# Moving three pieces of work inside a hand-ordered attention and expert kernel: a normalisation step, a weight split, and the transposes of the last two bodies

## The chip, the cores and the metric

The kernel runs on one core of one Trainium2 chip. The metric is the device time of one execution in microseconds (us), the median of several runs. The engines are named as in the profile: PE (TensorE, matrix products), PEld (its weight loads), DVE (VectorE), ACT (ScalarE), POOL (GpSimd) and SP (SyncE, which here only issues DMAs).

## The reference

```python
tok = einsum('bnd,de->bne', patches(x), W) + b            # 32 images, 36 patches of 768 values
h   = layernorm(concat([cls, tok]) + pos) * gamma + beta  # 37 rows of 256
h   = concat([h, txt])                                    # + 32 text rows: 69 rows
a   = layernorm(h)                                        # the front norm
q, k, v = a @ Wq, a @ Wk, a @ Wv                          # 16 heads of 64
p   = softmax(q @ k.T / 8 + position_bias)
h   = h + (p @ v) @ Wo
f   = layernorm(h)                                        # the back norm
w   = softmax of the two largest of f @ gate_w            # 8 experts
out = h + sum over the two experts e: w[e] * (silu(f @ Wu[e]) * (f @ Wv[e])) @ Wo[e]
```

Everything is float32. Large products run as three products of rounded parts: high with high, low with high, high with low.

## The kernel before, in words

The 32 images form 8 groups of 4, so a group has 276 columns (4 times 69 rows). The kernel is a software pipeline written out by hand. It runs "bodies" b = -1 to 7, and a body has four rounds r = 0 to 3. In body b the attention of group b runs, group b + 1 is prepared (token product, front norm), and group b - 1 goes through the back norm and the experts. A round handles two "pairs" (a pair is two heads): PE computes the scores of the two pairs of the next round, then the contexts (probabilities times values) of the two pairs of this round, and then a list of dense products, which `round_jobs` (L62) gives in three parts. Between the parts PE transposes the probabilities of the two pairs ahead (`probs_transposed`, L608), one pair ahead of the second part and one ahead of the third. Here they are called the first and the second transposes of a round.

A pair of scores goes through this chain: PE scores (L601), DVE adds the bias and takes the maximum (L1195, L1200), POOL subtracts the maximum (L1428), ACT takes the exponential (L799), DVE sums and inverts (L1209, L1211), POOL multiplies by the inverse (L1434, `normal_probs`), PE transposes (L608), ACT copies the result to `PT` (L809), and PE computes the context in the next round (L619). ACT and DVE then split the context in a high part (L804) and a low part (L947, the helper `lo_part`).

Each engine runs its own list strictly in order, and the lists meet only at semaphores. The dense products and the contexts share four PSUM banks in turn, in the order of the table `ORDER`; a job starts on PE when the engine that reads the job four places earlier has emptied that bank (`taken`).

The back norm of a group (`back_stats`, `shift_of`, `rows_back`) is made in round 0: DVE takes mean and variance, POOL raises the variance to the power -0.5 (`power("back", ...)`, L1409), DVE makes the shift (L1137), and DVE and ACT write the normalised rows `xn`, which PE transposes (job `xb`, L514). In bodies 0 and 1 these transposes stand in round 1, from body 2 on at the end of round 0. The job `logit` (L553), which follows in round 1, waits until DVE has written the low part of `xb`.

From token tile 5 on, the token product uses split weights (`Wtok_parts`). Tile 5 is multiplied in round 3 of body 2. The weights are split in two halves of 128 by 768: ACT writes the high part (L938), DVE the low part (L947). The names `woa` and `wob` are the two halves of the output projection, `q`, `k`, `vT` the projections, `vback` the transposed values, `xf` the transposed front rows whose parts are `XT_hi` and `XT_lo`.

Of the kernel before, what the change touches and what calls it, by code (L numbers as in the profile page):

```python
# [52 lines left out]
def two(kind, m):  # L53

    return [(kind, m // ROUNDS, m % ROUNDS * 2 + i) for i in range(2)] if 0 <= m < ALL_ROUNDS else []


def both(kind, g, *which):
    return [(kind, g, i) for i in which]


def round_jobs(b, r):  # L62


    m = ROUNDS * b + r
    f, a, k = b + 1, b, b - 1
    qk = list(zip(two("q", m + 2), two("k", m + 2))) or [(), ()]
    qk0, qk1 = (list(j) for j in qk)
    v, vback = two("vT", m + 1), two("vback", m + 1)
    tok = [("tok", b + 3, 0)] if b + 3 < XTILES else []  # L70
    up = [both("u", k, i) + both("v", k, i) for i in range(FT)]
    xf = both("xf", f, 0, 1) if f > 0 else []
    wT = both("wT", k, 0) if k < LAST else []
    woa, wob = (both(kind, a, 0, 1) for kind in ("woa", "wob"))
    if r == 0:
        parts = (qk0 + both("aback", k, 0, 1) + qk1 + v + both("down", k - 1, 0), vback + both("down", k - 1, 1),
                 (both("xb", k, 0, 1) if k else []) + both("yback", k - 1, 0, 1))
    elif r == 1 and k < 0:
        parts = (qk0 + qk1 + v + tok, vback, [])
    elif r == 1 and k == 0:  # L80
        parts = (qk0 + both("xb", k, 0, 1) + qk1 + both("logit", k, 0) + up[0] + up[1] + v, vback + up[2][:1], up[2][1:])
    elif r == 1:
        parts = (qk0 + both("logit", k, 0) + up[0] + qk1 + up[1] + v, vback + up[2][:1], up[2][1:])
    elif r == 2 and b < 0:
        parts = (qk0 + qk1, [], [])
    elif r == 2 and k < 0:
        parts = (v + woa[:1] + xf + woa[1:], qk0 + qk1, vback)
    elif r == 2 and b < LAST:
        parts = (v + wT + up[3] + xf + (woa if tok else woa[:1]), qk0 + qk1, vback)
    elif r == 2:  # L90
        parts = (v + wT + up[3] + vback + woa, [], [])
    elif b < 0:
        parts = (qk0 + v + qk1 + tok, vback, [])
    elif b == 0:
        parts = (qk0 + v + qk1 + wob[:1], vback, wob[1:])
    elif tok or b == LAST:
        parts = (qk0 + tok + v + qk1, vback + wob[:1], wob[1:])
    else:
        parts = (qk0 + v + qk1 + woa[1:], vback + wob[:1], wob[1:])
    return [[j for j in part if j[0] == "tok" or 0 <= j[1] < GROUPS] for part in parts]  # L100
# [57 lines left out]
def build(nc, xp, txt, wtok, btok, cls, pos, posx, gamma, beta, wqkv, wo, table, gatew, wup, wdown, onehot, h0, spread, out):  # L158
    with ExitStack() as ctx:
        def sb(name, shape, dt=F32):  # L160
            return ctx.enter_context(nc.sbuf_tensor(name, shape, dt))
# [66 lines left out]
        wT = sb("wT", [P, COLS], F32R)  # L228
# [46 lines left out]
        x_hi_ready, x_split, Wtok_hi, Wtok_split = map(sem, ("x_hi_ready", "x_split", "Wtok_hi", "Wtok_split"))  # L275
# [461 lines left out]
        def _(act):  # L737
# [136 lines left out]
            for b in BODIES:  # L874
                back, front = 0 <= b - 1 < GROUPS, 0 < b + 1 < GROUPS
                for r in ROUNDS_OF[b]:
                    m = ROUNDS * b + r
                    first, between, behind = round_jobs(b, r)
                    ahead = pairs_of(m + 1)
                    split = pieces_of.get((b, r), [])  # L880
                    early = b == 0 and r < 2 or (b, r) == (1, 0)
                    if early:
                        piece(split[0])
                    if front and r == 2:
                        rows_front(b + 1, b + 2)
                    for p in pairs_of(m):
                        context_high_part(p)
                    if b < 0 and r == 2:
                        piece(split[0])
                    if early:  # L890
                        exp(ahead[0])
                    for kind, g, i in first:
                        dense(kind, g, i)
                        place = kind, i % 2
                        if ahead and not early and place == (("vT", 1) if r == 2 else ("k", 0)):
                            exp(ahead[0])
                        if b < 0 and place == ("vT", 0):
                            piece(split[0])
                        if ahead and place == (("k", 0) if early else EXP_BEHIND[back][r]):
                            exp(ahead[1])  # L900
                            for i in split[1:] if early or b < 0 else split[:1]:
                                piece(i)
                            if back and r == 3:
                                high_part(b - 1, 0)
                        if back and r == 3 and place == ("vT", 1):
                            high_part(b - 1, 1)
                    if b >= 2 and r == 0:
                        rows_back(b - 1, (0, 1)).then_inc(ln_out["back"], 1)
                    if back and r == 1:
                        gate_exp(b - 1)  # L910
                    if back and r == 3:
                        if not ahead:
                            high_part(b - 1, 0)
                            high_part(b - 1, 1)
                        high_part(b - 1, 2)
                        high_part(b - 1, 3)
                    if ahead:
                        probs_moved(ahead[0])
                    for j in between:
                        dense(*j)  # L920
                    if b >= 0 and not early:
                        for i in split[1:]:
                            piece(i)
                    if ahead:
                        probs_moved(ahead[1])
                    for j in behind:
                        dense(*j)
                    if b < 0 and r == 2:
                        piece(split[1])
                    if b == 1 and r == 0:  # L930
                        rows_back(b - 1, (0, 1)).then_inc(ln_out["back"], 1)
                    if r == 0 and FIRST_SPLIT <= b + 3 < XTILES:
                        act.wait_ge(x_loaded[0], 16 * (b + 3))
                        act.wait_ge(dense_done, Job("tok", b + 2, 0).number + 1)
                        act.copy(x_parts[0][:], xt[0][:]).then_inc(x_hi_ready, 1)
                    if b == 1 and r in (2, 3):
                        half = slice(3 * (r - 2), 3 * (r - 2) + 3)
                        act.copy(Wtok_parts[0][:, half, :], Wtok[:, half, :]).then_inc(Wtok_hi, 1)  # L938
                    if (b, r) == (0, 3):
                        act.wait_ge(gate_const, 16)  # L940
                        act.copy(Wgate[:, :, 0, :], gate_f[:, :, :]).then_inc(gate_hi, 1)
# [3 lines left out]
        def _(dve):  # L945
# [318 lines left out]
            for b in BODIES:  # L1264
                back, front = 0 <= b - 1 < GROUPS, 0 < b + 1 < GROUPS
                tile = b + 3 < XTILES
                for r in ROUNDS_OF[b]:
# [95 lines left out]
                    if r == 3:  # L1363
# [27 lines left out]
                        if b >= 0:  # L1391
                            for i in split[1:]:
                                piece(i)
                            dense("wob", b, 1)
                    if b == 1 and r in (2, 3):
                        half = slice(3 * (r - 2), 3 * (r - 2) + 3)
                        dve.wait_ge(Wtok_hi, r - 1)
                        lo_part(Wtok_parts[1][:, half, :], Wtok[:, half, :], Wtok_parts[0][:, half, :]).then_inc(Wtok_split, 1)
                    if (b, r) == (0, 3):
                        dve.wait_ge(gate_hi, 1)  # L1400
# [4 lines left out]
        def _(pool):  # L1405
            def power(kind, g):
                t, n = ln[kind], P if kind == "front" else RT
                pool.wait_ge(ln_var[kind], g + 1)
                pool.tensor_tensor(t["rs"][0:n, :], t["ve"][0:n, :], minus_half[0:n, :], ALU.pow).then_inc(ln_rstd[kind], 1)  # L1409
# [21 lines left out]
            def normal_probs(m):  # L1431
                pr = prob[m % 2]
                pool.wait_ge(recip_ready, m + 1)
                pool.tensor_tensor(pr[:], pr[:], rc[m % 2][:].unsqueeze(2).to_broadcast((S, 2 * GB, S)),  # L1434
                                   ALU.mult).then_inc(probs_ready, 1)
# [40 lines left out]
            for b in BODIES:  # L1476
                back, front = 0 <= b - 1 < GROUPS, 0 < b + 1 < GROUPS
                tile = b + 3 < XTILES
                for r in ROUNDS_OF[b]:
# [9 lines left out]
                        power("front", b + 1)  # L1489
                    if ahead:  # L1490
                        normal_probs(ahead[0])
                    if back and r == 0:
                        power("back", b - 1)
                    if back and r == 1:
                        gating(b - 1, 0)
# [1 line left out]
                        low_part(b - 1, 0)  # L1497
                    if ahead:
                        normal_probs(ahead[1])
                    if back and r == 3:  # L1500
                        low_part(b - 1, 1)
                    if back and r == 1:
# [67 lines left out]
```

## Time and profile before

| | us |
|---|---|
| median of 3 runs | 500.92 |
| the three runs | 500.87, 500.92, 504.03 |
| the profiled execution | 504.12 |
| its span (first to last instruction) | 502.4 |
| PE busy | 487.6 (97%) |
| DVE busy | 365.6 (73%) |
| ACT busy | 292.2 (58%) |
| POOL busy | 233.6 (46%) |
| mean granted TensorE clock in the span | 0.991 of full speed |

PE is the engine to look at: the other three have room. A busy PE is not a PE at its peak, since the end of a matmul is modelled: a 128x276 product is shown with some 0.29 us but the next one starts 0.13 us later. So waits are best read from start to start. The profiled execution is one of the longer ones: it lies 3.20 us above the median of the three runs.

### The profile page before, as it was taken

To read this page: it belongs to the slowest core of one execution; us is meant where nothing else is said; L and a number is where in the kernel's file an instruction comes from. 1 tells how busy PE (TensorE), PEld (TensorE's weight loads), DVE (VectorE), ACT (ScalarE), POOL (GpSimd) and SP (SyncE) were. 2 spreads that over 40 slices of the span, in tenths; PEclk is the share of its full clock that TensorE was granted. 3 is DMA by queue.
4 is the path that set the end of the run, shared out by engine and by line. 5 is a ranking of instruction groups with operands and counts; after the bars stand their busy time and mean duration, and the time that the engine had idled before them with its cause. 6 is when DMAs were issued, how large, how long until landed. Compare 5 with 4: busy or idle time off the path is not lost.

```text
span 502.4 us, 13793 instructions
## 1 busy us (share of the span) xinstructions
PE 487.6 (97%) x5488; PEld 468.3 (93%) x5488; DVE 365.6 (73%) x813; ACT 292.2 (58%) x704; POOL 233.6 (46%) x240
## 2 busy tenths in 40 slices
PE   8999999899999999999999999999999999999995
PEld 6898899799999999999999999999999999999985
DVE  2777866858587986879577985879587885668573
ACT  3167567447656665566656665566655575656642
POOL 3356533434364553635464553636464454534522
PEclk9999999979999999999999999999999999999999
DMA  5445104100201120101201210101200101001100
GB/s 200 155 136 181 51 23 118 44 2 3 57 14 40 58 57 4 54 17 42 57 4 51 59 43 16 54 14 46 57 1 12 58 23 26 1 17 33 48 23 24
DMA packets 17005, 24.16 MB, mean 48 GB/s; under 512 B 1715, under 2 KB 13326, under 8 KB 16910
## 3 DMA queue, kind: packets, MB, share of 16 engines
q1 hardware_dynamic: 16696, 22.82, 16.0%
q8 instruction: 44, 0.72, 0.6%
q10 hardware_dynamic: 246, 0.46, 0.3%
q14 instruction: 19, 0.16, 0.1%
HBM read 19.74 MB, written 4.58 MB: 48 GB/s over the span
## 4 chain that ended last, share of the span: by engine, by line
PE 85%; DVE 5%; ACT 3%; POOL 3%; issue 2%; DVEq 0%; POOLq 0%; ACTq 0%
PE psD L479 18%; PE psD L481 16%; PE psD L480 16%; PE psD L619 7%; PE psP L601 7%; PE psP L608 6%; PE psD L529 5%; PE psD L505 3%; POOL prob L1434 1%; PE psD L625 1%; PE psD L589 1%; DVE prob L1195 1%; PE psD L510 1%; ACT V L762 1%; PE psD L555 1%
## 5 line engine op out<-in xcount | busy, mean ns | idle before, releaser
L1428 POOL TENSOR_TENSOR prob<-prob,mx 69x552 f32<-69x552 f32 x64 | 71.7, 1120 | 163.1 <-DVE mx L1200 163.1
L479 PE MATMUL psD<-XT_hi,Wqkv_hi 128*128 128x276 f32 x384 | 117.0, 305 | 0.2 <-DVE XT_lo L947 0.2
L481 PE MATMUL psD<-XT_hi,Wqkv_lo 128*128 128x276 f32 x384 | 112.2, 292 | 0.0
L480 PE MATMUL psD<-XT_lo,Wqkv_hi 128*128 128x276 f32 x384 | 111.4, 290 | 0.0
L1434 POOL TENSOR_TENSOR prob<-prob,rc 69x552 f32<-69x552 f32 x64 | 77.5, 1216 | 29.7 <-DVE rc L1211 29.5
L479 PEld LDWEIGHTS psD<-XT_hi,Wqkv_hi 128*128 128x128 f32 x384 | 72.8, 190 | 3.0 <-issue 0.4
L480 PEld LDWEIGHTS psD<-XT_lo,Wqkv_hi 128*128 128x128 f32 x384 | 73.0, 190 | 0.0
L481 PEld LDWEIGHTS psD<-XT_hi,Wqkv_lo 128*128 128x128 f32 x384 | 72.7, 189 | 0.0
L1195 DVE TENSOR_TENSOR prob<-psP,bias 69x552 f32<-69x552 f32 x64 | 46.2, 723 | 32.1 <-PE psP L601 31.8
L804 ACT CAST ctxT_hi<-psD 128x276 fp32r<-128x276 f32 x64 | 24.9, 389 | 46.0 <-PE psD L619 42.9
L1209 DVE TENSOR_REDUCE sm<-prob 69x8 f32<-69x552 f32 x64 | 45.6, 713 | 4.8 <-ACT prob L799 4.3
L1200 DVE TENSOR_REDUCE mx<-prob 69x8 f32<-69x552 f32 x64 | 46.4, 724 | 2.2
L799 ACT ACTIVATE prob<-prob 69x552 f32<-69x552 f32 x64 | 42.6, 665 | 9.0 <-POOL prob L1428 8.9
L809 ACT COPY PT<-psP 69x552 f32<-69x552 f32 x64 | 39.2, 615 | 11.2 <-PE psP L608 8.6
L608 PE MATMUL psP<-ident,prob 69*69 69x69 f32 x512 | 42.4, 226 | 3.1 <-POOL prob L1434 3.0
L608 PEld LDWEIGHTS psP<-ident,prob 69*69 69x69 f32 x512 | 40.6, 142 | 4.3 <-POOL prob L1434 4.1
L601 PE MATMUL psP<-K,Q 64*69 64x69 f32 x1024 | 40.7, 228 | 0.7 <-ACT PT L809 0.5
L601 PEld LDWEIGHTS psP<-K,Q 64*69 64x69 f32 x1024 | 35.6, 140 | 6.0 <-issue 5.1
L479 PE MATMUL psD<-XB_S,Wup_hi 128*128 128x276 f32 x128 | 39.5, 308 | 0.3 <-DVE XB_S L947 0.3
L619 PE MATMUL psD<-PT,V 69*64 69x69 f32 x1024 | 39.1, 229 | 0.3 <-ACT PT L809 0.3
L758 ACT COPY vT<-psD 128x276 f32<-128x276 f32 x64 | 24.5, 386 | 25.1 <-PE psD L481 25.0
L479 PE MATMUL psD<-ctxT_hi,Wo_hi 128*128 128x276 f32 x128 | 38.9, 304 | 0.0
(221 smaller groups left out, 1190.0 us busy)
## 6 DMA issues: line engine op xcount, KB each, us to landing
gate_rows<-spread SPq DMA_DIRECT2D x14, 276.0 KB, 4.3
xt<-xp SPq DMA_DIRECT2D x9, 384.0 KB, 4.1
out<-gate_rows SPq DMA_DIRECT2D x7, 276.0 KB
stage<-wqkv SPq DMA_DIRECT2D x5, 384.0 KB, 3.4
h_res<-h SPq DMA_DIRECT2D x4, 276.0 KB
xt<-h SPq DMA_DIRECT2D x4, 276.0 KB
pos_rows<-posx SPq DMA_DIRECT2D x8, 128.0 KB, 4.0
text<-txt SPq DMA_DIRECT2D x8, 128.0 KB, 4.3
```

Source lines behind the costliest of these rows:

```text
L479: pe.matmul(out_ap, w[0], x[0], start=first, stop=False)
L480: pe.matmul(out_ap, w[0], x[1], start=False, stop=False)
L481: return pe.matmul(out_ap, w[1], x[0], start=False, stop=last)
L601: mm = pe.matmul(pair_banks(m)[:, h, at], Q[m % 2][r, at], K[m % 2][r, at], start=True, stop=True)
L608: mm = pe.transpose(pair_banks(m)[:, h, S * b:S * b + S], prob[m % 2][:, GB * h + b, :], ident[0:S, 0:S])
L619: mm = pe.matmul(psD[r, job.bank, at], V[m % 2][:, b, r], PT[m % 2][:, h, at], start=True, stop=True)
L799: act.activation(pr[:], pr[:], ACT.Exp, scale=SCALE).then_inc(exp_done, 1)
L1195: dve.tensor_tensor(prob[m % 2][:].rearrange("p (h b) k -> p h b k", h=2), pair_banks(m)[:, :, 0:COLS].rearrange("p h (b k) -> p h b k", b ...
L1200: dve.tensor_reduce(mx[m % 2][:], prob[m % 2][:], AX.X, ALU.max).then_inc(max_ready, 1)
L1209: dve.tensor_reduce(sm[m % 2][:], prob[m % 2][:], AX.X, ALU.add).then_inc(sum_ready, 1)
L1428: pool.tensor_tensor(pr[:], pr[:], mx[m % 2][:].unsqueeze(2).to_broadcast((S, 2 * GB, S)), ALU.subtract).then_inc(shifted, 1)
L1434: pool.tensor_tensor(pr[:], pr[:], rc[m % 2][:].unsqueeze(2).to_broadcast((S, 2 * GB, S)), ALU.mult).then_inc(probs_ready, 1)
```

## The change

Three places change, and none adds or removes an instruction that computes.

1. On POOL, in round 0 of body 1, the power of the back norm moves behind the multiplication of the second pair by its inverse sums. Before, it stood between the two multiplications. From body 2 on it stays between them.
2. On ACT and DVE, the two halves of the token weights are split at the ends of rounds 1 and 2 of body 2. Before, this was at the ends of rounds 2 and 3 of body 1.
3. On PE, in round 2 of body 6 (and on ACT, whose list follows the same parts) the first transposes move behind the first two of the four query and key products. In round 2 of body 7, the second half of `woa` moves in between the two sets of transposes; before, they stood back to back behind it. The order of the jobs among themselves, and so their banks, stays.

```diff
@@ round_jobs
     elif r == 2 and k < 0:
         parts = (v + woa[:1] + xf + woa[1:], qk0 + qk1, vback)
+    elif r == 2 and tok:
+        parts = (v + wT + up[3] + xf + woa, qk0 + qk1, vback)
     elif r == 2 and b < LAST:
-        parts = (v + wT + up[3] + xf + (woa if tok else woa[:1]), qk0 + qk1, vback)
+        parts = (v + wT + up[3] + xf + woa[:1] + qk0, qk1, vback)
     elif r == 2:
-        parts = (v + wT + up[3] + vback + woa, [], [])
+        parts = (v + wT + up[3] + vback + woa[:1], woa[1:], [])
@@ scalar
-                    if b == 1 and r in (2, 3):
-                        half = slice(3 * (r - 2), 3 * (r - 2) + 3)
+                    if b == 2 and r in (1, 2):
+                        half = slice(3 * (r - 1), 3 * (r - 1) + 3)
                         act.copy(Wtok_parts[0][:, half, :], Wtok[:, half, :]).then_inc(Wtok_hi, 1)
@@ vector
-                    if b == 1 and r in (2, 3):
-                        half = slice(3 * (r - 2), 3 * (r - 2) + 3)
-                        dve.wait_ge(Wtok_hi, r - 1)
+                    if b == 2 and r in (1, 2):
+                        half = slice(3 * (r - 1), 3 * (r - 1) + 3)
+                        dve.wait_ge(Wtok_hi, r)
                         lo_part(Wtok_parts[1][:, half, :], Wtok[:, half, :], Wtok_parts[0][:, half, :]).then_inc(Wtok_split, 1)
@@ gpsimd
-                    if back and r == 0:
+                    if b >= 2 and r == 0:
                         power("back", b - 1)
@@
                     if ahead:
                         normal_probs(ahead[1])
+                    if (b, r) == (1, 0):
+                        power("back", b - 1)
```

The list of POOL in rounds 0 and 1 of body 1, before (`prob<-prob,mx` subtracts the maximum, `prob<-prob,rc` multiplies by the inverse sums, `rs_back` is the power of the back norm):

```order
L1428 TENSOR_TENSOR prob<-prob,mx 69x552 x2
L1434 TENSOR_TENSOR prob<-prob,rc 69x552
L1409 TENSOR_TENSOR rs_back<-ve_back,minus_half 92x3
L1434 TENSOR_TENSOR prob<-prob,rc 69x552
L1428 TENSOR_TENSOR prob<-prob,mx 69x552 x2
L1409 TENSOR_TENSOR rs_front<-ve_front,minus_half 128x3
```

and with the change (its lines are two further on):

```order
L1430 TENSOR_TENSOR prob<-prob,mx 69x552 x2
L1436 TENSOR_TENSOR prob<-prob,rc 69x552 x2
L1411 TENSOR_TENSOR rs_back<-ve_back,minus_half 92x3
L1430 TENSOR_TENSOR prob<-prob,mx 69x552 x2
L1411 TENSOR_TENSOR rs_front<-ve_front,minus_half 128x3
```

Both multiplications now come ahead of the power, which DVE's variance releases.

The list of DVE at the turn from round 1 to round 2 of body 2, with the change (`xn_text` is the last step of the front norm; behind the bias and the maximum of the first pair come the low parts of the two contexts):

```order
L1139 SCALAR_TENSOR_TENSOR nm_front<-mv_front,rs_front 128x3
L1149 TENSOR_SCALAR xn_text<-text,mv_front,rs_front 128x256
L949 TENSOR_TENSOR Wtok_parts_lo<-Wtok,Wtok_parts_hi 128x768
L1197 TENSOR_TENSOR prob<-psP,bias 69x552
L1202 TENSOR_REDUCE mx<-prob 69x8
L949 TENSOR_TENSOR ctxT_lo<-psD,ctxT_hi 128x276 x2
```

The third row is new at this place; before, the bias followed `xn_text` directly. The second half stands in the same way ahead of the bias of round 3, behind `x_parts_lo`.

The list of PE in round 2 of body 6, with the change, from the end of the first half of `woa` (`ctxT`) to the first transposes; the first query product is the one on `XT` and `Wqkv`:

```order
L482 MATMUL psD<-ctxT_lo,Wo_hi 128x276
L483 MATMUL psD<-ctxT_hi,Wo_lo 128x276
L481 MATMUL psD<-XT_hi,Wqkv_hi 128x276
L482 MATMUL psD<-XT_lo,Wqkv_hi 128x276
...
L483 MATMUL psD<-XT_hi,Wqkv_lo 128x276
L610 MATMUL psP<-ident,prob 69x69 x8
```

Twelve products on `XT` now stand ahead of the eight transposes; before, the transposes came directly behind the products on `ctxT`.

## Rows read from the trace of the kernel before

**Rows 1.** The page, part 4: the chain that ended last, by engine.

```profile
PE 85%; DVE 5%; ACT 3%; POOL 3%; issue 2%; DVEq 0%; POOLq 0%; ACTq 0%
```

**Rows 2.** Timeline of PE, body 1: start, duration, operation, [idle before, releaser].

```profile
99.57 0.72 PE L608 MATMUL psP<-ident,prob 69*69 69x69 f32 x8 [2.21 <-POOL prob L1434]
...
118.81 1.22 PE L601 MATMUL psP<-K,Q 64*69 64x69 f32 x32
```

**Rows 3.** Timeline of POOL, round 0 of body 1.

```profile
97.20 1.24 POOL L1409 TENSOR_TENSOR rs_back<-ve_back,minus_half 92x3 f32<-92x3 f32 x1 [2.24 <-DVE ve_back L1016]
98.41 1.10 POOL L1434 TENSOR_TENSOR prob<-prob,rc 69x552 f32<-69x552 f32 x1
```

**Rows 4.** Timeline of DVE, rounds 0 and 1 of body 1.

```profile
95.39 0.20 DVE L1211 RECIPROCAL rc<-sm 69x8 f32<-69x8 f32 x1
...
105.15 0.72 DVE L1195 TENSOR_TENSOR prob<-psP,bias 69x552 f32<-69x552 f32 x1
...
108.68 0.80 DVE L947 TENSOR_TENSOR XB_S<-psD,XB_S 128x276 fp32r<-128x276 f32 x2 [0.83 <-ACT XB_S L752]
```

**Rows 5.** A window of body 1: length; busy PE, PEld, DVE, ACT, POOL; PEclk, DMA share, GB/s.

```profile
100.20:107.10 6.90, 6.90 (x78) 6.48 (x77) 4.17 (x8) 2.77 (x6) 1.50 (x2) 0.53 0.01 2
```

**Rows 6.** Timeline of PE, body 0: second transposes, then contexts.

```profile
62.12 0.66 PE L608 MATMUL psP<-ident,prob 69*69 69x69 f32 x8
...
64.34 1.19 PE L619 MATMUL psD<-PT,V 69*64 69x69 f32 x32
```

**Rows 7.** Timeline of PE: first scores of five rounds, bodies 2 and 3, and contexts.

```profile
148.46 1.22 PE L601 MATMUL psP<-K,Q 64*69 64x69 f32 x32
162.56 1.22 PE L601 MATMUL psP<-K,Q 64*69 64x69 f32 x32
177.12 1.22 PE L601 MATMUL psP<-K,Q 64*69 64x69 f32 x32
178.27 1.19 PE L619 MATMUL psD<-PT,V 69*64 69x69 f32 x32
205.77 1.22 PE L601 MATMUL psP<-K,Q 64*69 64x69 f32 x32
219.61 1.22 PE L601 MATMUL psP<-K,Q 64*69 64x69 f32 x32
```

**Rows 8.** Timeline of DVE, start of round 2 of body 2.

```profile
179.44 0.94 DVE L947 TENSOR_TENSOR ctxT_lo<-psD,ctxT_hi 128x276 fp32r<-128x276 f32 x2
```

**Rows 9.** Timeline, turn from round 2 to 3 of body 1: ACT, DVE, PE.

```profile
133.98 0.84 ACT L938 CAST Wtok_parts_hi<-Wtok 128x768 fp32r<-128x768 f32 x1
...
134.86 0.96 DVE L947 TENSOR_TENSOR Wtok_parts_lo<-Wtok,Wtok_parts_hi 128x768 fp32r<-128x768 f32 x1 [5.49 <-ACT Wtok_parts_hi L938]
...
137.62 2.86 PE L505 MATMUL psD<-Wtok,xt 128*128 128x256 f32 x12 [0.27 <-DVE ctxT_lo L947]
```

**Rows 10.** Timeline, turn from round 1 to 2 of body 2: ACT, PE.

```profile
177.51 0.60 ACT L822 ACTIVATE xn_tok<-tokx,nm_front,rs_front 128x256 f32<-128x256 f32 x1
179.02 0.88 ACT L804 CAST ctxT_hi<-psD 128x276 fp32r<-128x276 f32 x2 [0.91 <-PE psD L619]
...
181.21 0.37 PE L479 MATMUL psD<-XB_S,Wup_hi 128*128 128x276 f32 x1
```

**Rows 11.** Timeline, round 2 of body 6: DVE, PE.

```profile
413.08 0.86 DVE L947 TENSOR_TENSOR XT_lo<-psD,XT_hi 128x144 fp32r<-128x144 f32 x4
...
413.57 0.72 PE L608 MATMUL psP<-ident,prob 69*69 69x69 f32 x8 [0.24 <-POOL prob L1434]
```

**Rows 12.** Timeline, round 2 of body 7: POOL, PE, ACT.

```profile
467.80 2.17 POOL L1434 TENSOR_TENSOR prob<-prob,rc 69x552 f32<-69x552 f32 x2 [1.29 <-DVE rc L1211]
...
470.28 1.16 PE L608 MATMUL psP<-ident,prob 69*69 69x69 f32 x16
471.73 1.22 PE L619 MATMUL psD<-PT,V 69*64 69x69 f32 x32 [0.30 <-ACT PT L809]
...
470.98 1.13 ACT L809 COPY PT<-psP 69x552 f32<-69x552 f32 x2
```

## The prediction

> **What bounds the kernel now.** I read the chain of waits first: 85% of it is PE, so PE's issue sets the end and only what makes PE wait or run slowly is worth time [rows 1]. Then the timeline of PE. The reader is to see one large gap: in body 1 the second transposes of round 0 start at 99.57, after 2.21 us in which PE waited for POOL [rows 2]. POOL's timeline says why: the product that PE waits for started only at 98.41, behind the power of the back norm, which ran 1.24 us and had itself waited for DVE's variance until 97.20 [rows 3]. The inverse sums that this product needs were done at 95.59 (95.39 + 0.20) [rows 4]. The table of windows gives a second price: right behind that gap the granted clock is 0.53 for 6.9 us, which is the lower of the two levels, 1.2 GHz instead of 2.4 [rows 5]. PE had stood idle those 2.21 us before it fell. Elsewhere PE waits little: 0.27 us for a bank in round 3 of body 1 [rows 9], 0.24 us for POOL in body 6 [rows 11], 0.30 us for ACT in body 7 [rows 12]. These are the places that the change touches.
>
> **Edit 1, the power on POOL.** Nothing is added. The second product can start at some 95.67 (inverse sums at 95.59 plus the 0.08 us that a releaser takes) and ends 1.10 later, at 96.77. PE is free at 99.57 - 2.21 = 97.36, so it no longer waits. The power now stands behind that product, but it still waits for the variance until 97.20, when POOL has been free for 0.4 us: it is not late, and neither are DVE and ACT behind it, which make the rows for `xb`. So 2.21 us go in round 0.
>
> How much does round 1 keep? From second transposes to contexts an undisturbed stage needs 64.34 - 62.12 = 2.22 us [rows 6], so the contexts start at 97.36 + 2.22 = 99.58. The same round in body 2 lasts 177.12 - 162.56 = 14.56 us from scores to scores, of which 178.27 - 177.12 = 1.15 lie ahead of the contexts [rows 7], so 13.41 behind them. Body 1 has the six `xb` transposes there in addition, an estimated 0.5 (eight transposes are shown with 0.66 [rows 6]). At the full clock DVE becomes late in one place: the low parts of `xb`, for which `logit` waits. DVE starts on the contexts 179.44 - 178.27 = 1.17 us behind PE [rows 7, 8], needs 0.85 for two low parts (0.94 shown, less the overlap), then from the second bias to the end of the front norm 108.68 - 0.83 - 105.15 = 2.70, then 0.80 [rows 4, 8]: 5.5 us behind the contexts, and with 0.1 for the release 5.6. PE would be there after 1.2 for the contexts, 24 query and key products at 0.13, and 0.5: 4.8. So 0.8 us are given back. Round 2 then starts at 99.58 + 13.41 + 0.5 + 0.8 = 114.3 instead of 118.81 [rows 2]: **4.5 us earlier** in the profiled execution, 2.2 from the wait and 2.3 from the clock (3.1 if nothing were given back).
>
> The Trainium skill ("TensorE: Matmul & The Clock Gate", Terms) prices a low clock as its duration times the share of pulses lost. By that it costs 6.9 x 0.5 = 3.45 us here, and the profiled execution would come to 504.12 - 2.21 - 3.45 + 0.3 (the other edits, below) = 498.8. The rows of the round give less, since DVE cannot follow at once; either time lies in the forecast's own range.
>
> **Edit 2, the token weights.** Removed from body 1: the wait of 0.27 [rows 9]; as a product is shown 0.16 us longer than its distance to the next, from start to start it costs 0.43. The second half held up DVE at the start of body 2: that round 0 lasts 162.56 - 148.46 = 14.10 us, in body 3 it lasts 219.61 - 205.77 = 13.84 [rows 7], so 0.26 more goes. Together 0.69 gone.
>
> Added in body 2: ACT takes the first half from 177.51 and has until 179.02 before the contexts reach it [rows 10]; the high part of 0.84 [rows 9] and the 0.60 that were there before fit. DVE waits for it until some 178.38, and behind it are queued the bias of round 2 and the low parts that empty the two context banks. In body 1 the first bank came free 137.62 - 134.86 = 2.76 us after the split began [rows 9]; here that is 181.14, and the second one 0.35 later, 181.49. The job that needs the second is shown at 181.21 [rows 10], so PE loses 0.28, and some 0.15 more where the late DVE step frees the bank of `woa`: 0.4. The second half lies at the end of round 2, as the first did in body 1, with the token product again the job that wants the bank: again 0.43. Sum 0.85 added, 0.69 removed: **0.15 later**. Bounds: 0.69 earlier if DVE catches up everywhere, 0.8 later if both waits double.
>
> **Edit 3, the transposes.** Body 6: the first transposes waited 0.24 us and started at 413.57. Now the first query product stands there, but it needs the low parts of `XT`, of which the first half is ready at 413.08 + 0.43 = 413.51 and the second at 413.94 [rows 11]. So PE starts at about the same 413.57, now waiting for DVE: **nothing**. Bounds: 0.40 earlier (no wait left), 0.1 later. Body 7: the first transposes can run at 470.28 - 1.53 = 468.75, but POOL's first product ends only at 467.80 + 1.10 = 468.90: 0.2 us are lost there. In return the 0.30 us before the contexts go. But the second pair's copy on ACT starts 0.7 behind its transposes (470.98 against 470.28 [rows 12]) and takes 0.6, which is then in the open; the second pair's context starts near 472.45 instead of 472.31: **0.15 later**. Bounds: 0.4 earlier, 0.2 later.
>
> **Sum.** The profiled execution took 504.12, of which 502.4 is span and 1.7 lies around it: 504.12 - 4.5 + 0.15 + 0 + 0.15 = 499.9. It lies 3.20 above the median of 500.92. The low clock, with 2.3 to 3.1, is the only thing in the trace of that size that can come and go, so I take the two runs near 500.9 to be without it. For them only the wait goes: 500.92 - 2.21 + 0.3 = 499.0. I **predict 499.2 us**, nearer the median's route, since its runs carry no estimate of the clock; its own range is 498.3 to 500.1.
>
> **The rivals.**
> - *The wait is given back* (12%): the PE time won in round 0 is half lost in round 1, where ACT's copies of `V` stand ahead of the copy of the second pair and DVE's low parts are late. For it: the 0.8 above. Against: the stage of body 0, with the same order on ACT, needs no more than 2.22 [rows 6]. Half of 2.21 comes back: 500.3.
> - *Slower* (7%): the splits in body 2. There DVE also splits the token rows, and it waits for ACT at the head of its queue in two rounds running. If that holds PE for as long as the wait now removed, 2.2 us in one piece, the clock falls there too, and the distance between the runs, 3.2, is paid: 499.2 - 0.85 + 2.2 + 3.2 = 503.8 (the 0.85 counted above drop out). It decides from about that length on; the waits of 0.24 to 0.30 did not lower the clock. Against: ACT is through before the contexts reach it.
> - *Both levels carry the low clock* (10%): the 3.20 between runs come from elsewhere, say the start. Then 4.5 go from the median as well: 500.92 - 4.5 + 0.3 = 496.7, or 495.9 with nothing given back. One trace cannot exclude it; against it stands only that the size fits the low clock.
> - *It does not do what it says* (5%): DVE's second sum comes later than here, PE still waits: 500.92 + 0.3 = 501.2.
>
> **Numbers.** That leaves 66% for the forecast. The range 496.5 to 500.6 takes in the forecast, the first and the third rival; left out are the second and fourth, 12%, and the tail of the third. One per cent of 500.92, from 495.9 to 505.9, is about what a measurement of this kernel can tell from no change. All cases but the end of the third lie inside that, and a time above it needs two stalls of the second rival: faster 0.05, same 0.92, slower 0.03.
>
> **What would show it.** In the profile of the changed kernel: second transposes in body 1 near 97.4 with no wait, the power still at 97.2, granted clock 1.0 through 100 to 107, `logit` waiting for DVE's low part of `xb`; no wait in round 3 of body 1, two of some 0.4 us in rounds 2 and 3 of body 2, for DVE's low parts of the contexts; in body 6 a wait of PE for `XT_lo` in place of POOL; in body 7 a short wait of the first transposes. Wrong it would be if the clock fell at another place, or if runs fell into two levels as before.

## The result and the profile after

| | us |
|---|---|
| before, median of 11 runs | 500.87 (499.70 to 504.06) |
| after, median of 11 runs | 496.59 (495.71 to 499.88) |
| ratio, with its 95% interval | 0.9911 (0.9886 to 0.9935) |
| profiled execution, before and after | 504.12 and 496.06 |
| predicted | 499.2 (496.5 to 500.6) |

The kernel became 4.28 us faster, 0.86%. That lies just inside the range, but the forecast had a gain of 1.7 where 4.28 were measured. The time is that of the third rival, "both levels carry the low clock": 496.7.

The page of after, its totals and the chain that ended last:

```profile
span 494.3 us, 13793 instructions
PE 481.1 (97%) x5488; PEld 463.3 (94%) x5488; DVE 364.5 (74%) x813; ACT 292.9 (59%) x704; POOL 233.7 (47%) x240
PE 87%; DVE 4%; ACT 3%; POOL 2%; issue 2%; POOLq 0%; DVEq 0%; ACTq 0%
```

PE's share of the chain rose from 85% [rows 1] to 87%. PE is busy 6.5 us less with the same 5488 instructions: PE ran at a higher pace, which a shorter wait cannot do. (More than half of it belongs to the start, where nothing was changed; the table below separates the two.)

The timeline of PE in body 1 of after (start, duration, operation, [idle before, releaser]): the second transposes of round 0, the contexts of round 1, and the first product of `logit`.

```profile
93.20 0.66 PE L610 MATMUL psP<-ident,prob 69*69 69x69 f32 x8
...
95.42 1.19 PE L621 MATMUL psD<-PT,V 69*64 69x69 f32 x32
...
100.98 0.22 PE L555 MATMUL psD<-Wgate,XB_S 128*92 128x16 f32 x1 [0.60 <-DVE XB_S L949]
```

The wait of 2.21 for POOL [rows 2] is gone, and a wait of 0.60 for DVE's low part of `xb` is new. POOL in the same round, then DVE's shift behind it:

```profile
91.67 1.11 POOL L1436 TENSOR_TENSOR prob<-prob,rc 69x552 f32<-69x552 f32 x1 [0.70 <-DVE rc L1213]
93.22 1.24 POOL L1411 TENSOR_TENSOR rs_back<-ve_back,minus_half 92x3 f32<-92x3 f32 x1 [0.43 <-DVE ve_back L1018]
...
94.49 0.16 DVE L1139 SCALAR_TENSOR_TENSOR nm_back<-mv_back,rs_back 92x3 f32<-92x3 f32 x1 [0.76 <-POOL rs_back L1411]
```

The product now stands ahead of the power, which had to wait 0.43 us for the variance even so: as forecast, it is not late. The windows behind the transposes (length; busy PE, PEld, DVE, ACT, POOL; granted clock, DMA share, GB/s):

```profile
91.00:101.00 10.00, 9.14 (x127) 8.62 (x126) 8.72 (x26) 7.50 (x18) 5.35 (x5) 1.00 0.08 29
101.00:117.00 16.00, 16.00 (x185) 15.67 (x186) 12.86 (x31) 10.71 (x26) 7.47 (x8) 1.00 0.01 3
```

The granted clock is 1.00 throughout this stretch, against 0.53 for 6.9 us before [rows 5].

**Where the time went, stage by stage.** A round is measured from its first scores to those of the next, in the two profiled executions. The rounds that are not listed agree within 0.02 us.

| stage | before | after | difference |
|---|---|---|---|
| start of the program to the first scores | 28.98 | 24.99 | -3.99 |
| body 1, round 0 | 12.15 | 9.73 | -2.42 |
| body 1, round 1 | 18.60 | 16.39 | -2.21 |
| body 1, round 3 | 15.18 | 14.62 | -0.56 |
| body 2, round 0 | 14.10 | 13.83 | -0.27 |
| body 2, round 2 | 14.46 | 14.91 | +0.45 |
| body 2, round 3 | 14.19 | 14.72 | +0.53 |
| body 6, round 2 | 13.39 | 13.51 | +0.12 |
| body 7, scores of round 2 to the last matmul | 36.49 | 36.80 | +0.31 |
| sum | | | -8.04 |

The two executions are 8.06 us apart, and half of this is in the first row, where nothing was changed. Without it the stages give -4.05, close to the -4.28 between the medians. So the profiled execution of before was a particularly long one, for a reason at its start. The token product there (24 products of 128x256) is the plainest row, from the timeline of PE, before:

```profile
7.32 2.07 PE L688 MATMUL psP<-affine_row,ones 1*128 1x512 f32 x2
9.19 1.05 PE L689 MATMUL psP<-affine_row,ones 1*128 1x256 f32 x2
10.17 7.96 PE L505 MATMUL psD<-Wtok,xt 128*128 128x256 f32 x24
17.96 2.41 PE L697 MATMUL psP<-wo_part 128*69 128x64 f32 x36
```

and after:

```profile
7.25 1.12 PE L690 MATMUL psP<-affine_row,ones 1*128 1x512 f32 x2
8.21 0.59 PE L691 MATMUL psP<-affine_row,ones 1*128 1x256 f32 x2
8.73 5.45 PE L507 MATMUL psD<-Wtok,xt 128*128 128x256 f32 x24
14.02 2.41 PE L699 MATMUL psP<-wo_part 128*69 128x64 f32 x36
```

Windows of the same stretch, columns as above, before:

```profile
11.00:13.00 2.00, 2.00 (x6) 1.55 (x6) 1.86 (x6) 1.28 (x4) 0.74 (x1) 1.00 0.17 38
13.00:15.00 2.00, 2.00 (x6) 1.58 (x5) 0.10 (x1) 0.00 (x0) 0.55 (x1) 1.00 0.93 350
15.00:17.00 2.00, 2.00 (x10) 1.77 (x9) 1.28 (x5) 0.00 (x0) 0.01 (x1) 1.00 0.01 5
```

and after:

```profile
9.00:11.00 2.00, 2.00 (x11) 1.74 (x11) 1.58 (x5) 1.15 (x5) 1.29 (x2) 1.00 0.43 147
11.00:13.00 2.00, 2.00 (x11) 1.77 (x10) 1.75 (x8) 0.79 (x1) 0.56 (x1) 1.00 0.83 277
13.00:15.00 2.00, 2.00 (x22) 1.82 (x21) 1.53 (x3) 0.00 (x0) 1.75 (x2) 1.00 0.29 117
```

The number in brackets counts the products that reach into a window: 11 in two microseconds after, and 6 before, about half the pace, until some 15 us into the span. The trace of before has its own measure for it: the later token product takes 2.86 us for 12 products [rows 9], 0.24 each, as after does here (5.45 for 24, 0.23), while the first one took 0.33 each. From start to start it costs 17.96 - 10.17 = 7.79 against 14.02 - 8.73 = 5.29, which is 2.50 of the 3.99; the four small products ahead of it, at the same low pace, cost 1.37 more (2.85 against 1.48). The clock column shows 1.00 in both, so it is the number of products that tells the reader. I call this the **late start** below.

The trace itself says why the column is silent. Its list of granted levels begins, with the full level, 15.3 us into the span in the trace of before and 7.1 us in that of after; ahead of its first entry nothing is recorded, and the column prints 1.00 there. In the other eight traces of this document the list begins at 5.4 to 7.8 us, and their first scores stand at 24.65 to 25.79. Every profiled execution starts at the low pace: the 22 transposes at 2.43 us, PE's first work, take 4.96 us before and 4.88 after, 0.22 each, while 20 transposes behind the token product take 2.41, 0.12 each. In the late start the full level came 15.3 - 7.1 = 8.2 us later. At half the pace an estimated 4.1 us of work is lost in that time, against the 3.99 of the table.

**The other places.** Round 2 of body 2 after, on PE: the job that wants the first context bank, the job that wants the second, and the transposes ahead of part 2.

```profile
167.66 1.22 PE L603 MATMUL psP<-K,Q 64*69 64x69 f32 x32
...
171.69 0.40 PE L572 MATMUL psD<-ident,gate_parts 92*8 92x92 f32 x3
172.04 0.39 PE L481 MATMUL psD<-XB_S,Wup_hi 128*128 128x276 f32 x1
...
177.50 0.66 PE L610 MATMUL psP<-ident,prob 69*69 69x69 f32 x8
```

The second bank's job starts 172.04 - 167.66 = 4.38 us behind the scores, before 181.21 - 177.12 = 4.09 [rows 7, 10]: 0.29 lost, where the prediction had 0.28. No wait is shown for it, since the products before it are drawn longer than their distance; only the starts tell. The round as a whole loses 0.45. Round 3 of body 2 (token product), round 2 of body 6 and round 2 of body 7, on PE:

```profile
186.91 0.39 PE L481 MATMUL psD<-Wtok_parts_hi,x_parts_hi 128*128 128x256 f32 x1 [0.27 <-DVE ctxT_lo L949]
...
405.22 0.36 PE L481 MATMUL psD<-XT_hi,Wqkv_hi 128*128 128x276 f32 x1 [0.34 <-DVE XT_lo L949]
...
464.21 0.71 PE L621 MATMUL psD<-PT,V 69*64 69x69 f32 x16 [0.16 <-ACT PT L811]
```

The first is the wait of body 1 with its 0.27 [rows 9], moved to body 2. The second stands in place of the 0.24 for POOL [rows 11]. The third replaces the 0.30 [rows 12] by 0.16, but stands ahead of the second pair's context, and the stage is 0.31 longer.

### The profile page after: what moved, and what is told of

The parts are those of the page before. It is cut to its first block, busy times and chain, and to the rows that moved or that the text cites. A ratio compares the mean times of both kernels' runs of the same rounds, so it can differ in the third digit from the quotient of the medians.

```text
span 494.3 us, 13793 instructions
## 1 busy us (share of the span) xinstructions
PE 481.1 (97%) x5488; PEld 463.3 (94%) x5488; DVE 364.5 (74%) x813; ACT 292.9 (59%) x704; POOL 233.7 (47%) x240
## 4 chain that ended last, share of the span: by engine, by line
PE 87%; DVE 4%; ACT 3%; POOL 2%; issue 2%; POOLq 0%; DVEq 0%; ACTq 0%
PE psD L481 19%; PE psD L483 17%; PE psD L482 17%; PE psD L621 7%; PE psP L603 7%; PE psP L610 6%; PE psD L531 5%; PE psD L507 2%; PE psD L627 1%; POOL prob L1436 1%; PE psD L546 1%; PE psD L591 1%; ACT V L764 1%; PE psD L512 1%; PE psD L557 1%
```

## The experiments

Two theories stood against each other, and the expectations go by them. By the one (A where they are lettered) the low clock of body 1 is in most executions of the kernel before, also in those near 500.9, and the 3.2 us to the profiled execution are the late start. By the other (B), the prediction's own, the runs near 500.9 have no low clock. Every execution has its own time and mean granted clock; the medians and ratios stand against runs of the kernel before on the same chip (median 500.26 in the first four, 500.88 in the last four).

### The kernel before, unchanged

> The kernel before, unchanged, profiled and timed again. Theory A (the low clock of body 1 is in every execution, and the spread of some 4 us between executions comes from the start, where the full clock is granted earlier or later): the mean granted clock of nearly every execution, short or long, is some 0.7 points lower than the 0.997 to 1.0 of the changed kernel's, that is 0.990 to 0.993; in the profile round 1 of body 1 lasts near 18.6 us, while the time of the first scores lies anywhere between 25 and 29 us and goes with the total. Theory B (the forecast's: only the executions near 504 us carry the low clock): executions near 500.5 us show a clock of 0.997 or more, and a profile near 500.5 us shows round 1 of body 1 with some 16.4 us.

500.45, ratio 1.0001 (0.9971 to 1.0031). Its 12 runs and the 49 of the kernel before beside all eight experiments, by time and mean granted clock:

| time | clock | of the 12 | of the 49 |
|---|---|---|---|
| 497.5 to 498.4 | 0.998 to 0.999 | 3 | 7 |
| 499.4 | 0.995 | 0 | 3 |
| 499.9 to 501.9 | 0.988 to 0.993 | 7 | 34 |
| 503.8 to 504.1 | 0.991 | 2 | 5 |

So runs near 500.5 have the same clock as the profiled 504.12, which had 0.991. The low clock does not divide 500.9 from 504; it divides 498 from 500.5. The profiled run of this kernel took 501.43. First PE at the second transposes of round 0, then the window behind their start (columns as above):

```profile
95.71 1.20 PE L608 MATMUL psP<-ident,prob 69*69 69x69 f32 x8 [2.20 <-POOL prob L1434]
```

```profile
96.30:106.60 10.30, 10.30 (x98) 9.91 (x97) 6.03 (x14) 4.55 (x11) 3.08 (x3) 0.53 0.01 2
```

Its start took 25.12 us, not 28.98, and its clock was low for 10.3 us. That is a run near the median, with the low clock and without the late start. The two profiles of this kernel are 504.12 - 501.43 = 2.69 us apart: the start is 3.86 shorter, and rounds 0 and 1 of body 1, with 12.65 and 19.24, are together 1.14 longer. So the late start is what sets the 504 apart. The first theory holds, with two corrections: 7 of 49 runs are free of the low clock, at a median of 497.91, and the low clock does not always last equally long (round 1 took 19.24 where 18.6 had been expected).

### The wait filled with work

```diff
+                    if (b, r) == (1, 0):
+                        for _ in range(18):
+                            pe.transpose(pair_banks_all(ahead[1])[:, 0, 384:512], ident[:, :], ident[:, :])
                     probs_transposed(ahead[1])
```

(`pair_banks_all`, not shown, gives the banks of a pair.) On PE 18 transposes of the identity, which nobody reads, stand in the wait; the wait for POOL itself stays as long.

> The kernel before, with 18 more 128x128 transposes on PE, whose result nobody reads, in front of the second transposes of round 0 of body 1, in the place of the 2.2 us of waiting. The wait stays as long, PE is only not idle in it. Theory A: the clock does not fall in round 1, and the median is 2.0 to 2.6 us below the kernel before; round 0 stays at 12.1 to 12.3 us, round 1 lasts 16.2 to 16.6. Theory B: the median falls by less than 0.7 us, as only about one execution in four has a low clock to lose. A third possibility, that the clock falls for another reason than the idle PE: no change, round 1 stays at 18.6.

498.14 (497.74 to 501.60, 12 runs), ratio 0.9956 (0.9933 to 0.9979), 2.1 us faster. The clock is 0.997 to 1.0 in all 12 runs. First the timeline of PE, then the window behind it (columns as above):

```profile
93.38 2.13 PE L737 MATMUL psP<-ident 128*128 128x128 f32 x18
95.74 0.72 PE L613 MATMUL psP<-ident,prob 69*69 69x69 f32 x8 [0.24 <-POOL prob L1442]
```

```profile
96.40:103.00 6.60, 6.31 (x95) 5.83 (x94) 5.19 (x13) 4.69 (x12) 2.51 (x3) 1.00 0.01 2
```

Round 0 stays at 12.16, round 1 falls to 16.28. Work that does nothing makes the kernel faster, because the clock no longer falls behind it. That shows two things: the low clock follows from PE standing idle there, and at the median it is worth 2.1 us, on top of the wait.

### Edit 1 alone

The two hunks of POOL in the change, and nothing else.

> Edit 1 alone: the power behind the second multiplication in body 1, all else as before. Theory A: 4.4 to 4.8 us below the kernel before (2.4 in round 0, 2.2 in round 1), so as fast as the full change or some 0.4 us faster. Theory B: 2.2 us for most executions, and the other 2 us of the full change must come from edits 2 or 3.

495.52 (495.39 to 499.36, 9 runs), ratio 0.9910 (0.9880 to 0.9939), 4.74 us faster. Rounds 0 and 1 of body 1 take 9.72 and 16.39, as in after; the clock is 0.997 to 1.0 in every run. Against the runs without a low clock (497.91, or 498.14 with the wait filled) the wait itself is worth 2.4 to 2.6. So edit 1 gives the whole gain. By the rounds, the rest of the change loses some 0.6 of it (0.15 by edit 2, 0.45 by edit 3, below); the times of the kernels are too close to show that.

### Edit 2 alone

The hunks of ACT and DVE in the change.

> Edit 2 alone: the token weights split in body 2. By the rounds of the two traces: 0.83 gone from round 3 of body 1 and round 0 of body 2, 0.98 added in rounds 2 and 3 of body 2: 0.1 to 0.2 us slower, which is the same within the measurement. The rival, that this edit brings the 2 us which edit 1 was not forecast to bring: 1.5 us or more faster.

500.41 (497.82 to 504.13, 12 runs), ratio 1.0007 (0.9980 to 1.0035). The median is 0.15 later, but the interval takes in no change; the rounds are sharper. They are 14.62 in round 3 of body 1, and 13.84, 14.90 and 14.72 in rounds 0, 2 and 3 of body 2: -0.56, -0.26, +0.44, +0.53, together **+0.15**. Its profile shows a second thing. First PE in the timeline, from its wait to `logit`, then the window behind the wait (columns as above):

```profile
95.84 0.72 PE L608 MATMUL psP<-ident,prob 69*69 69x69 f32 x8 [2.20 <-POOL prob L1434]
96.48 1.59 PE L601 MATMUL psP<-K,Q 64*69 64x69 f32 x32
98.00 1.19 PE L619 MATMUL psD<-PT,V 69*64 69x69 f32 x32
...
102.67 0.29 PE L481 MATMUL psD<-XT_hi,Wqkv_lo 128*128 128x276 f32 x1
103.56 0.22 PE L553 MATMUL psD<-Wgate,XB_S 128*92 128x16 f32 x1 [0.60 <-DVE XB_S L947]
```

```profile
96.50:103.30 6.80, 6.31 (x95) 5.83 (x94) 5.39 (x13) 4.88 (x12) 2.72 (x3) 1.00 0.01 4
```

The wait is there, with the same 2.20, and the clock did not fall; the run took 498.22. So the wait lowers the clock in most executions and not in all, which is how 498 and 500.5 come about.

### The full change again

> The full change again, on the chip of the next three. With theory A confirmed by the first four runs (most executions of the kernel before carry the low clock of body 1, none of a kernel without the wait): 4.0 to 4.5 us below the kernel before.

496.01 (495.59 to 496.80, 6 runs), ratio 0.9892 (0.9856 to 0.9928), 4.87 us faster, somewhat more than the 4.0 to 4.5 expected; its rounds are those of the table above within 0.02, and its first scores stand at 25.79.

### Edit 3 alone

The hunk of `round_jobs`.

> Edit 3 alone: the transposes of bodies 6 and 7. By the rounds of the two traces: round 2 of body 6 goes from 13.39 to 13.5 us, where PE waits for the low part of XT instead of POOL; from the scores of round 2 of body 7 to the last matmul 0.2 to 0.4 us more. In sum 0.2 to 0.5 us slower, less than the timing can tell. The rival, that standing apart the transposes hide a wait: 0.3 us faster or more, and no wait of PE in round 2 of body 6.

500.49 (499.70 to 504.40, 12 runs), ratio 1.0004 (0.9978 to 1.0031). Round 2 of body 6 takes 13.51, the end of body 7 36.82: +0.12 and +0.33, the losses of the full change. As a time they cannot be told from nothing. In this profile the clock was low for some 3.4 us only, the shortest of the three lengths seen, and round 1 of body 1 took 17.47:

```profile
94.00:98.00 4.00, 2.17 (x34) 2.10 (x36) 1.69 (x3) 1.78 (x4) 1.78 (x2) 0.82 0.26 68
98.00:101.50 3.50, 3.50 (x51) 3.30 (x50) 2.23 (x5) 1.09 (x4) 1.11 (x1) 0.72 0.02 5
101.50:104.00 2.50, 2.50 (x23) 2.41 (x21) 2.36 (x8) 2.06 (x6) 1.13 (x2) 1.00 0.00 0
```

### Edit 1, with the split placed where it delays nobody

Edit 3 is left out. ACT writes the high half in the middle of round 2 of bodies 1 and 2, behind the emptying of the first bank of `woa`, and DVE the low half at the end of the same rounds, by when it has long been ready:

```diff
+ if b in (1, 2) and r == 2 and place == ("woa", 0):        # ACT, behind dense("woa", ...)
+     half = slice(3 * (b - 1), 3 * (b - 1) + 3)
+     act.copy(Wtok_parts[0][:, half, :], Wtok[:, half, :]).then_inc(Wtok_hi, 1)
- if b == 1 and r in (2, 3):                                # DVE
-     dve.wait_ge(Wtok_hi, r - 1)
+ if b in (1, 2) and r == 2:
+     dve.wait_ge(Wtok_hi, b)
```

> Edit 1, without edit 3, and in place of edit 2 the two halves of the token weights are rounded on ACT in the middle of round 2 of bodies 1 and 2, behind the copy of the first output projection, where ACT waits for PE; DVE's low halves stand at the end of those rounds. If the waits of edit 2 came from DVE standing in front of the bias until ACT was through: round 3 of body 1 lasts 14.6, round 0 of body 2 13.84, rounds 2 and 3 of body 2 14.47 and 14.2, and the median is 5.3 to 5.8 us below the kernel before, 0.8 below edit 1 alone. If the place on ACT holds up the copies that PE needs: round 2 of body 1 or 2 grows by 0.3 us or more and the gain is gone.

495.17 (494.28 to 495.84, 6 runs), ratio 0.9877 (0.9843 to 0.9911), 5.71 us faster. Round 3 of body 1 takes 14.63 and rounds 0, 2, 3 of body 2 take 13.83, 14.47, 14.18: the gains of edit 2 are kept (0.55 and 0.27), its losses are gone. By the rounds that is 0.82 less than with edit 1 alone; by the times, on two chips, it cannot be told. PE no longer waits for DVE ahead of either token product. One half stands at the end of round 2 of body 2 on DVE here as in the full change; only ACT's copy comes earlier, and round 3 takes 14.18 instead of 14.72. That half on DVE, in the full change and here:

```profile
184.14 0.96 DVE L949 TENSOR_TENSOR Wtok_parts_lo<-Wtok,Wtok_parts_hi 128x768 fp32r<-128x768 f32 x1 [5.15 <-ACT Wtok_parts_hi L940]
```

```profile
178.01 1.49 DVE L947 TENSOR_TENSOR Wtok_parts_lo<-Wtok,Wtok_parts_hi 128x768 fp32r<-128x768 f32 x1
```

Here it takes 1.49 us instead of 0.96 and yet costs PE nothing: it no longer waits, and is through 3.0 us before the scores release the bias. So in the full change that half costs PE time because DVE waits for ACT, with a bias and two bank emptyings queued behind it, and not by its own length.

### The same, with the front norm's statistics behind `xb`

```diff
- if r == 1 and b + 1 < GROUPS:                             # DVE, round 1
+ if r == 1 and b + 1 < GROUPS and b != 1:
      front_stats(...)
...
      dense("xb", b - 1, 1)                                 # in the branch of b == 1
+     front_stats(b + 1, (b + 2,))
```

> The kernel before this one in the list, and in round 1 of body 1 DVE takes the statistics of the front norm behind the low parts of xb instead of ahead of them. If those statistics are what makes logit wait (0.60 us of idle PE with edit 1): the wait falls to 0.1 to 0.3 us, round 1 of body 1 lasts 15.9 to 16.1 instead of 16.4, and the median is 0.3 to 0.5 us lower still. If ACT's high part of xb is as late: no change.

494.60 (494.10 to 498.24, 6 runs), ratio 0.9877 (0.9838 to 0.9915), 6.28 us faster. PE ahead of `logit`:

```profile
100.42 0.22 PE L553 MATMUL psD<-Wgate,XB_S 128*92 128x16 f32 x1 [0.21 <-DVE XB_S L947]
```

The wait falls from 0.62 in the kernel of the step before to 0.21 and round 1 of body 1 from 16.38 to 15.99. So it was DVE's late start on the low parts, as the prediction said, and it could be taken away. By its median this is the quickest of the kernels, 6.28 us ahead of before and 1.41 ahead of the full change on the same chip; its distance to the step before it, 0.57, is less than the spread of their runs, and only the round's 0.39 is shown.

## Why the prediction was right and wrong

**Edit 1 in the profiled execution: right.** Forecast were 4.5 us, 2.2 from the wait and 2.3 from the clock, with some time given back to `logit`. The rounds gave 2.42 and 2.21, together 4.63, and 0.60 us of wait at `logit` where 0.8 were forecast. Against the profile of edit 2 alone, which has the wait and no low clock (12.15 and 16.29), rounds 0 and 1 were longer by 1.18 us where the clock was low for 3.4 us, by 2.31 for 6.9 and by 3.45 for 10.3.

The Trainium skill ("TensorE: Matmul & The Clock Gate", Terms) prices the low clock as its duration times the share of pulses lost. By that rule an estimate for the three is 1.7, 3.45 and 5.15 us. Here the measurement decides, and for the 6.9 us the rows show the reason: PE itself loses nearly that much, but the program gets less back. From the second transposes to the last query and key product ahead of `logit` PE takes 102.67 - 95.84 = 6.83 us with the clock up. In before, with 6.9 us of low clock, it takes 109.21 - 99.57 = 9.64:

```profile
109.21 0.29 PE L481 MATMUL psD<-XT_hi,Wqkv_lo 128*128 128x276 f32 x1
109.62 0.22 PE L553 MATMUL psD<-Wgate,XB_S 128*92 128x16 f32 x1
```

That is 2.81 us. It would be some 0.37 more, 3.18, but with the clock up the scores take 98.00 - 96.48 = 1.52 instead of 1.15 [rows 7], since their second pair may start only when ACT has copied `PT`. And `logit` follows 0.89 behind that product instead of 0.41, as it waits for DVE's low part of `xb`: 0.48 goes back, and 2.33 is left, the 2.31 of the rounds.

**Edit 2: right.** Forecast: 0.69 gone, 0.85 added, 0.15 later. Measured: 0.83 gone, 0.98 added, 0.15 later. The two errors of 0.13 to 0.14 cancel.

**Edit 3: its sizes missed, mainly in one term.** For body 6 the forecast was nothing, bounded at 0.1 later; it was 0.12. For body 7 it was 0.15, bounded at 0.2; it was 0.31 to 0.33. The wait ahead of the second pair's contexts was foreseen, but not its whole cost.

**The step that failed** is none of these terms. It is: "The low clock, with 2.3 to 3.1, is the only thing in the trace of that size that can come and go, so I take the two runs near 500.9 to be without it. For them only the wait goes: 500.92 - 2.21 + 0.3 = 499.0." The runs near 500.9 do have the low clock: 34 of 49 runs lie there with a mean clock of 0.988 to 0.993. The 3.20 us come from the late start, worth 3.86 between the two profiles of before. It was in the trace all the while: the token product's 7.96 us, for 24 products that take 5.45 elsewhere. I had read the stages around the change and not the start, where nothing was changed. Two things fitted the size, and I took the one that I had looked at. With the sum on the median, 500.92 - 4.5 + 0.3 = 496.7, the prediction would have been off by 0.1: that was the third rival, which even named the start, and which I had given 10% with the words "against it stands only that the size fits the low clock". A fit of size deserved less than the weight that left the rival at one in ten, when the first token product held against the later one [rows 9] would have tested it.

**The other rivals.** Of the first (half of 2.21 given back) 0.60 is seen, all in round 1 and for DVE; ACT gave nothing back beyond the forecast, since from the second transposes to the contexts it is 95.42 - 93.20 = 2.22 in after too. The second (a stall in body 2 that lowers the clock) did not come: the losses there are 0.45 and 0.53, and the clock stays at 0.997 to 1.0. The fourth fell with the first row of after.

**What stays open.** Why the same 2.20 us lower the clock in some executions and not in others, and why the full clock came 8.2 us later in one start, no run here settles. That the runs some 3.3 to 3.8 us above the others (such as 499.88 of after, with a mean clock of 0.998) are late starts is read from one profile, that of before, and for the rest goes by the time alone.

## What to carry to other kernels

When a profiled execution is longer than the median, compare its stages, those far from the change too, with other executions before any distance between runs is given to a cause; a cause that only fits the size is a guess. A short wait of PE can cost twice its length where the clock falls behind it, and work put into the wait tells the two parts apart. An engine that waits at the head of its queue for another one costs what stands behind it: place the producer's step well ahead instead of moving the pair elsewhere.

## What the runs showed of the hardware

- One idle stretch of PE of 2.20 us lowered the granted clock to about half in 42 of the 49 runs by their mean clock, and the three profiles with it show it low for about 3.4, 6.9 and 10.3 us, which cost 1.18, 2.31 and 3.45. The profile with the wait and no drop shows that the wait does not suffice.
- At the start PE ran at about half its pace until some 15 us in the profiled execution of before, and until some 7 us in that of after, a difference of 3.99 us up to the first scores. The list of granted levels begins only there, at 15.3 and 7.1 us. The clock column printed 1.00 ahead of it in both, and the mean clock of 0.991 is that of runs near 500.5 too.
- A step of DVE on 92x3 values took 1.05 us (98.47 to 99.52) while POOL's product ran (98.41 to 99.51 [rows 3]), and 0.16 with POOL idle. Seven of the eight such steps in before start beside a POOL product and take 1.05 to 1.10; the eighth, with POOL idle, takes 0.16:

```profile
98.47 1.05 DVE L1137 SCALAR_TENSOR_TENSOR nm_back<-mv_back,rs_back 92x3 f32<-92x3 f32 x1 [0.76 <-POOL rs_back L1409]
```

  The Trainium skill ("SBUF — State Buffer", SBUF: two separate sides) says that between a GpSimd instruction and a DVE step with two SBUF inputs, whichever takes the shared port pair first holds it for its whole instruction. The pair of durations agrees, though no run here was made to test it.
